# Edge counts and places by one-hot products on TensorE, and a record scatter on GpSimd that waits for a count of TensorE's steps

**Trace summary.** The page is one execution under the profiler, slowest core; times in us unless marked ns, Lnnn a source line. Parts: engine busy times, 40 slices in busy tenths (PEclk is TensorE's granted clock), DMA queues, the critical chain, the costliest instruction groups (busy, mean ns, idle before and its releaser), DMA issues. The chain is left out here.

```text
span 9253.5 us, 125569 instructions
## 1 busy us (share of the span) xinstructions
PE 4967.1 (54%) x41151; PEld 4291.7 (46%) x41153; DVE 3190.7 (34%) x5138; ACT 1771.3 (19%) x2505; POOL 3330.0 (36%) x3497
## 2 busy tenths in 40 slices
PE   0001111111111965554887677777777777777596
PEld 0001111111111942223887666667767667666396
DVE  7974000000000678882123233333333333333233
ACT  0100000000000047774000022222222222222142
POOL 0016677777777000000000044455545555544000
PEclk9995555555555999997898788898889898888697
DMA  1331211111111622125687522222222222223284
GB/s 44 137 138 38 43 33 28 30 31 29 29 29 29 134 81 92 83 97 206 253 341 287 188 73 75 74 77 76 76 74 78 76 78 79 76 75 68 54 231 120
DMA packets 909223, 892.68 MB, mean 96 GB/s; under 512 B 326321, under 2 KB 814287, under 8 KB 902806
## 3 DMA queue, kind: packets, MB, share of 16 engines
q1 hardware_dynamic: 796676, 725.60, 24.0%
q0 software_dynamic: 112464, 166.06, 6.9%
HBM read 708.64 MB, written 182.60 MB: 96 GB/s over the span
## 5 line engine op out<-in xcount | busy, mean ns | idle before, releaser
L1809 POOL DMA_INDIRECT edge_mlp_b_rows<-b_table,edge_mlp_recs x1664 | 1625.7, 977 | 3899.8 <-DMA edge_mlp_recs<-out_records 3347.3
L1034 POOL DMA_INDIRECT out_records<-nodes_scatter_recs,nodes_scatter_rows x1650 | 1604.4, 972 | 630.5 <-issue 627.0
L1169 PE MATMUL sums_p_sum<-sums_attr,sums_hot 128*128 128x122 f32 x3328 | 586.2, 301 | 1861.3 <-issue 1793.2
L1169 PEld LDWEIGHTS sums_p_sum<-sums_attr,sums_hot 128*128 128x128 f32 x3328 | 520.1, 218 | 1927.7 <-issue 1927.7
L1863 PE MATMUL edge_mlp_p_pre<-edge_mlp_hot_t,edge_mlp_a_blk 128*128 128x128 f32 x3328 | 785.7, 324 | 403.8 <-DVE edge_mlp_hot_t L1932 229.4
L1136 DVE TENSOR_TENSOR sums_hot<-sums_p_iota,near_of_item 128x1024 f32<-128x1024 f32 x208 | 254.3, 1224 | 2128.1 <-remote 1862.8
L1932 DVE CAST edge_mlp_hot_t<-edge_mlp_p_turned 128x512 f32<-128x512 bf16 x416 | 287.7, 692 | 1966.4 <-remote 987.5
L1863 PEld LDWEIGHTS edge_mlp_p_pre<-edge_mlp_hot_t,edge_mlp_a_blk 128*128 128x128 f32 x3328 | 609.2, 228 | 451.1 <-DVE edge_mlp_hot_t L1932 234.5
L1832 PE MATMUL edge_mlp_p_m<-edge_mlp_w,edge_mlp_h 128*128 128x128 f32 x3328 | 656.1, 321 | 293.3 <-ACT edge_mlp_h L1893 276.4
L1864 PE MATMUL edge_mlp_p_pre<-c_ident,edge_mlp_b_rows 128*128 128x128 f32 x3328 | 748.1, 312 | 0.0
L1832 PEld LDWEIGHTS edge_mlp_p_m<-edge_mlp_w,edge_mlp_h 128*128 128x128 f32 x3328 | 548.4, 207 | 358.4 <-ACT edge_mlp_h L1893 314.5
(11 more groups left out here) (447 smaller groups left out, 6731.2 us busy)
## 6 DMA issues: line engine op xcount, KB each, us to landing
sum_x_tiles<-edge_counts SPq DMA_DIRECT2D x168, 768.0 KB, 6.2
edge_mlp_a_blk<-a_table SPq DMA_DIRECT2D x1664, 64.0 KB
edge_counts<-build_plane SPq DMA_DIRECT2D x28, 3136.0 KB, 8.8
sum_z_tiles<-edge_counts SPq DMA_DIRECT2D x49, 1792.0 KB, 8.8
sum_y_tiles<-edge_counts SPq DMA_DIRECT2D x84, 768.0 KB, 6.2
sums_attr<-in_edge_attr SPq DMA_DIRECT2D x100, 512.0 KB
sum_x_tiles<-edge_counts SPq DMA_DIRECT2D x56, 832.0 KB, 6.2
out_records<-place_padding SPq DMA_DIRECT2D x104, 256.0 KB
```

The source lines that it names most:

```text
L1034: pool.indirect_dma_start(out=out_rec, out_offset=bass.IndirectOffsetOnAxis(ap=rows[s][:, c:c + 1], axis=0), in_=recs[s][:, c], in_offset= ...
L1169: mm = pe.matmul(flat[:, ds(sums[c], FULL_W)], hot[s][:, c], attr[:, lo + n * BATCH + c], start=False, stop=True, skip_group_check=True)
L1809: pool.indirect_dma_start(out=b_rows[s][:, c], out_offset=None, in_=b_tab, in_offset=bass.IndirectOffsetOnAxis(ap=recs[s][:, c, FE + 1:FE ...
```

**Timings so far.**

| | us |
|---|---|
| median of 3 runs (9253.48 to 9292.34) | 9262.18 |
| the profiled execution | 9255.12 |
| its span, first to last instruction | 9253.5 |
| PE busy | 4967.1 (54%) |
| DVE busy | 3190.7 (34%) |
| POOL busy | 3330.0 (36%) |
| ACT busy | 1771.3 (19%) |
| mean granted clock of TensorE, share of full speed | 0.785 |

**Reference program.**

```python
x = _layernorm(x + gin(x, ...))        # two GIN convolutions: segment_sum(x[src], dst), twice
x = _layernorm(x + segment_sum(x[src] + x[dst] + edge_attr_64, dst))
x = _layernorm(x + edge_mlp_layer(x, ...))   # per edge: silu(silu([x[row], x[col], attr16, w/5] @ ew1 + eb1) @ ew2 + eb2)
                                             # summed by row = src, then a node MLP
x = _layernorm(x + gcn_like(x, ...))   # messages of x[row], x[col], summed by row = src
```

**Patch.**

- **Count.** `count_out` no longer compares with one block at a time. For 14 pieces of 120 columns (RANKED; the last is filled up with a block number that no block has) VectorE makes a one-hot of 49 blocks by 120 columns in one operation (`block_hots`, 5,880 elements to a partition, bf16), and PE multiplies it with a matrix of ones in 12 strips of 10 columns (490 wide), all into one bank of PSUM. One reduce turns 490 sums into 49.
- **Place.** `place_out` does without `position_step`. For each of the 14 pieces VectorE makes the one-hot again, adds it up in pairs (2,940 elements) and in fours (1,470), runs one scan over these, and keeps the sums of earlier pieces in `rest` and `behind`; PE builds each edge's place in PSUM from 48 matmuls with 490 columns to a piece; VectorE takes it out with three reduces (max over 49 blocks, up to 1,960 elements each). The records are assembled in 22 pieces of 75 columns instead of 11 of 150.
- **Scatter.** A semaphore `beats` is raised by PE: once for each 32 items of `edge_sums` (52 times), each 16 items of `build_counts` (150) and each plane of `in_pass` (28 a pass). POOL looks at it at the 1st, 7th, 13th and 19th scatter of each piece, a mark: at mark m, counted from 0 over all pieces, it waits until beats has come to m - 11. There are 264 marks. The first 12 wait for nothing, which are the 75 scatters ahead of the gathers.

```diff
 SC = 25
+MARKS = (0, 6, 12, 18)
+LEAD = 11
 PIECES = EC // SC
-WIDE = 150
+WIDE = 75
+RANKED = 120
+RANK_W = -(-EC // RANKED) * RANKED
+STRIP = 512 // NB
+QUAD = RANKED // 4
...
+    def block_hots(self, dve, k, to, j):
+        pairs = self.far_blk[:, j * RANKED:(j + 1) * RANKED].rearrange("p (q e) -> p q e", e=2)
+        return dve.tensor_tensor(to.rearrange("p b (q e) -> p b q e", e=2), bc(k["iota_wide"][0:EP, 0:NB], 2, RANKED // 2),
+                                 bc(pairs, 1, NB), ALU.is_equal)
...
@@ count_out, TensorE @@
-            pe.matmul(p_off[0:EP, 0:NB], k["before"][0:EP, 0:EP], count[:], start=True, stop=True)
-            pe.matmul(p_tot[:, 0:NB], k["ones"][0:EP, :], count[:], start=True, stop=True).then_inc(summed, 1)
+            for j in range(pieces):
+                pe.wait_ge(hots_made, j + 1)
+                for g in range(strips):
+                    mm = pe.matmul(p_tot, ones_b[:], hots[j % 2][:, :, g * STRIP:(g + 1) * STRIP], start=j == 0 and g == 0,
+                                   stop=j == pieces - 1 and g == strips - 1)
+                mm.then_inc(hots_used, 1)
...
@@ count_out, VectorE @@
-            for b in steps(dve, NB):
-                dve.tensor_scalar(a.eq[:], a.blk["out"][:], k["iota"][0:EP, ds(b, 1)], 0.0, ALU.is_equal, ALU.add,
-                                  accum_out=count[:, ds(b, 1)]).then_inc(chain, 1)
+            for j in range(pieces):
+                if j >= 2:
+                    dve.wait_ge(hots_used, j - 1)
+                a.block_hots(dve, k, hots[j % 2][:], j).then_inc(hots_made, 1)
...
@@ place_out, TensorE, for each set of up to four strips @@
+                pe.wait_ge(ranks_asked, j + 1)
+                if n >= 2:
+                    pe.wait_ge(taken, n - 1)
...
+                for g in strip:
+                    pe.matmul(to[g - strip[0]], back[:], hots[h][:, :, g * STRIP:(g + 1) * STRIP], start=True, stop=False)
+                for g in strip:
+                    at = g * STRIP % QUAD
+                    pe.matmul(to[g - strip[0]], spread[0:EP, 0:EP], along[:, :, at:at + STRIP], start=False, stop=False)
...
+                mm.then_inc(ranked, 1)
...
@@ place_out, VectorE @@
-            for b in steps(dve, NB):
-                position_step(dve, a, a.iota, a.blk["out"], a.offset["out"], b, chain, 0)
...
+                        dve.wait_ge(ranked, n + 1)
...
+                        dve.tensor_reduce(to.rearrange("p (g c) -> p g c", c=STRIP),
+                                          p_rank[n % 2][0:EP, 0:w, 0:NB * STRIP].rearrange("p g (b c) -> p g c b", c=STRIP),
+                                          AX_X, ALU.max).then_inc(taken, 1)
...
+            for j in range(parts):
+                h = j % 2
+                step(a.block_hots(dve, k, hots[h][:], j))
+                step(dve.tensor_tensor(pairs[h][:], hots[h][:, :, 0:2 * QUAD], hots[h][:, :, 2 * QUAD:], ALU.add))
+                step(dve.tensor_tensor(fours[:], pairs[h][:, :, 0:QUAD], pairs[h][:, :, QUAD:], ALU.add))
+                step(dve.tensor_tensor_scan(runs[h][:, 1:1 + NB * QUAD], fours[:].rearrange("p b c -> p (b c)"),
+                                            k["zeros"][0:EP, 0:1].to_broadcast([EP, NB * QUAD]), 0.0, ALU.add, ALU.add))
+                step(dve.tensor_tensor(rest[h][0:EP], behind[:], runs[h][:, 0:NB * QUAD:QUAD], ALU.subtract))
+                dve.tensor_tensor(behind[:], rest[h][0:EP], runs[h][:, QUAD:1 + NB * QUAD:QUAD], ALU.add).then_inc(ranks_asked, 1)
+                if j > 0:
+                    take(j - 1)
...
@@ scatter_records, GpSimd @@
             for c in range(SC):
+                if c in MARKS:
+                    ahead = i * (3 * len(MARKS)) + (s * len(MARKS) + MARKS.index(c) - LEAD)
+                    if not isinstance(ahead, int) or ahead > 0:
+                        pool.wait_ge(beats, ahead)
+                        turnstile(pool, k["gate"], s, passed)
                 pool.indirect_dma_start(
...
@@ edge_sums, TensorE @@
+                            if c == 0 and n == 0 and u % 2 == 1:
+                                mm.then_inc(k["beats"], 1)
...
@@ build_counts, TensorE @@
+                    if s % 2 == 1:
+                        pe.sem_inc(k["beats"], 1)
...
@@ in_pass, TensorE @@
+                                if r == 0 and d == 0:
+                                    mm.then_inc(k["beats"], 1)
```

More of the change, by code:

```diff
@@ L331, in count_out @@
         sb, ps, sem, sems = st.sb, st.ps, st.sem, st.sems
[L332 removed]
+        hots = [sb(f"hots{h}", [EP, NB, RANKED], BF16) for h in range(2)]
+        ones_b, total = sb("ones_b", [EP, P], BF16), sb("total", [P, NB])
         whole, whole_i = sb("whole", [P, NB]), sb("whole_i", [P, NB], I32)
@@ L928, in place_out, with in_sets @@
         recs = [sb(f"recs{s}", [EP, WIDE, OUT_REC]) for s in range(2)]
+        hots = [sb(f"hots{h}", [EP, NB, RANKED], BF16) for h in range(2)]
+        pairs = [sb(f"pairs{h}", [EP, NB, 2 * QUAD], BF16) for h in range(2)]
+        fours, minus = sb("fours", [EP, NB, QUAD], BF16), sb("minus", [EP, EP], BF16)
+        runs = [sb(f"runs{h}", [EP, 1 + NB * QUAD], FP16) for h in range(2)]
+        rest, behind = [sb(f"rest{h}", [P, NB], FP16) for h in range(2)], sb("behind", [EP, NB])
+        spread, mask, back = sb("spread", [P, P], FP16), sb("mask", [EP, EP]), sb("back", [EP, EP], BF16)
+        p_rank = [ps(f"p_rank{h}", [P, BY, 512]) for h in range(2)]
+        ranks_asked, ranked, taken = sem("ranks_asked"), sem("ranked"), sem("taken")
         pad_set, prefilled, chain, spare_set = sem("pad_set"), sem("prefilled"), sem("chain"), sem("spare_set")
         cleared, attr_in, made, stored = sem("cleared"), *([sem(f"{n}{s}") for s in range(2)] for n in ("attr_in", "made", "stored"))
-        pieces = EC // WIDE
+        pieces, parts, strips = EC // WIDE, RANK_W // RANKED, RANKED // STRIP
+        sets = -(-strips // BY)
         lines = lin_rec.rearrange("(p c) w -> p c w", p=P)
         block = st.block()
+        def in_sets():
+            for j in range(parts):
+                for u in range(sets):
+                    yield j, j * sets + u, range(u * BY, min(strips, (u + 1) * BY))
         @block.sync
@@ new lines, in _ @@
+            for j in range(parts):
+                h = j % 2
[8 more added lines that the diff above has]
+                    take(j - 1)
+                dve.wait_ge(ranks_asked, j + 1)
@@ L1000, in _ @@
+            take(parts - 1)
+            dve.wait_ge(taken, parts * sets)
             row = a.row[0:EP]
             dve.wait_ge(spare_set, 1)
-            step(dve.tensor_copy(a.ints[:], a.pos[:]))
+            step(dve.tensor_scalar(a.ints[:], a.pos[:, 0:EC], -float(APART + 1), None, ALU.add))
             step(dve.tensor_scalar(row, a.ints[:], P - 1, None, ALU.bitwise_and))
```

82 lines of the change are left out of this document (57 added, 25 removed).

**Predicted.** The prediction took the scatter on POOL, holding TensorE from 930 to 3,019 us, as the bound. From 9,255 it took 60 (count), 57 (place), 70 (end of the plan) and 639 (paced scatter): 8,430 us, range 7,500 to 9,300.

**Effect.** New time over old: 0.861, so faster.

The changed kernel takes 7,978 us (median of 4 runs, 7,966.82 to 7,993.54) against 9,262 before: a ratio of 0.861, 95% interval 0.858 to 0.864. It is faster by 1,284 us; forecast were 8,430 us in a range of 7,500 to 9,300. The profiled execution has a span of 7,991.8 us.

What follows compares the result with a forecast made beforehand.

Steps and rivals of the forecast that it cites:

- The bound: Stretch from 930 to 3,019 us belongs to the scatter; without it, edge sums to end take 1,976 us, not 3,975.
- Count, place, end of the plan: Stages ahead of the edge sums: gains of 60, 57 and 70 us.
- The bound of -195: Place: lower end of its gain, if each store and load wait were as long for half a piece.
- h: Edge sums to sum_y: time TensorE is held with nothing queued at each of 252 marks, 5.0 us, 1,260 in all.
- the tail: After each burst of scatters: what PE has ended is told only about 1.2 us after the burst.
- The first rival: Short hold, h below 3: scatter itself bounds edge sums and counts, 8.2 us a beat; 7,550 us in all; chance 0.22.
- The clock: Edge sums and the two sums: lower granted clock would cost 230 and some 200 us; 100 taken.
- The slow release: Rival: PE takes 8.6 us to come free at each mark, h 16.8, time 11,400 us; chance 0.14.
- Serial: Rival: h between 7 and 8.6, TensorE and scatter take turns as before, 8,930 to 9,300 us; chance 0.14.
- The slow assembly: Rival in the place: assembling records in halves is slow, 195 us longer, 8,681 in all; within the forecast's range.
- Groups of six with pauses: Sign of being right: scatters in groups of six or seven with pauses, from about 800 to past 4,400 us.
- POOL without pauses in the counts: Sign of being wrong: in the new trace, POOL runs through the counts without pauses.

Runs made afterwards that it cites:

- the addition: Changed kernel with 1,048 waits in the counts going by the larger of the loaded number and one, as in all follow-up kernels; 7,831 us, ratio 0.859.
- e5: Changed kernel with the addition, scatters after the first round and their loads left out; edge sums to end of sum_y 2,031 us, with the scatter 2,931.
- e6: Changed kernel with the addition, VectorE making one-hots at most two batches ahead instead of four and six; 7,909 us, ratio 0.866.
- e2: Kernel before with the addition and the scatter's pacing alone, without the new count and place; 8,009 us, ratio 0.879.
- the one of 25: A burst in the changed kernel with the addition and one mark to a piece instead of four, 25 scatters each; 8,415 us, ratio 0.921.

**Why the prediction came out as it did.**

**The bound.** The scatter, not TensorE's work, held the stretch to 3,019 us: right. Without it the stretch is 1,976 us by the prediction's sum, and 2,031 with the addition's 60 in e5.

**Count, place, end of the plan.** Forecast 187 us, measured 199 to the first matmul of the edge sums. The one-hot was taken at 3.3 us and took 3.21, the pairs 1.7 and 1.69, the scan 3.3 and 3.22, the reduce 2.85 and 2.19. That SP's chain ends the place was right, and so was that halved pieces cost little: the assembly took 290 us (103 to 393) against 265, as forecast; the wait for a store fell from 15.6 us to 8.0, in the ratio of the bytes. The bound of -195 supposed a store's wait as long for half a piece; it halved.

**The step that failed is h.** It was 5.0 us and 100 us for the clock, together 1,360; it measured 3.6, together 916. The difference of 444 is nearly the whole distance from 8,430 to 7,978 (452). The forecast's mechanism, a hold for each burst, stands; its size was off in two ways. The first is when the hold begins. I let a burst be free for 3.3 us, and of the other 4.9 and the tail took off 1.1 for what is queued. A stretch of the edge sums in the changed kernel shows what happens:

```profile
906.47 0.97 POOL L1129 DMA_INDIRECT out_records<-nodes_scatter_recs,nodes_scatter_rows  x1 [2.10 <-remote]
...
906.64 9.24 PE L1264 MATMUL sums_p_sum<-sums_attr,sums_hot 128*128 128x122 f32 x64 [0.34 <-issue]
...
912.83 0.97 POOL L1129 DMA_INDIRECT out_records<-nodes_scatter_recs,nodes_scatter_rows  x1 [0.30 <-issue]
915.24 4.62 DVE L1231 TENSOR_TENSOR sums_hot<-sums_p_iota,near_of_item 128x1024 f32<-128x1024 f32 x4 [3.94 <-PE sums_p_sum L1264]
915.95 0.97 POOL L1129 DMA_INDIRECT out_records<-nodes_scatter_recs,nodes_scatter_rows  x1 [2.16 <-remote]
...
916.13 6.73 PE L1264 MATMUL sums_p_sum<-sums_attr,sums_hot 128*128 128x122 f32 x58 [0.24 <-issue]
...
922.32 0.96 POOL L1129 DMA_INDIRECT out_records<-nodes_scatter_recs,nodes_scatter_rows  x1 [0.30 <-issue]
...
924.71 1.22 DVE L1231 TENSOR_TENSOR sums_hot<-sums_p_iota,near_of_item 128x1024 f32<-128x1024 f32 x1 [4.85 <-remote]
```

The burst that begins at 906.47 ends at 913.8, and TensorE makes 64 matmuls without a break in 9.2 us; in the next, 58 in 6.7 of 7.3 us. It works on one-hots that VectorE made ahead: there are four buffers, 64 matmuls, just the work of one beat. I had read that depth as a reason to take h no lower; with two buffers (e6) h in the edge sums is 4.5, near the 5.0. What came right is the tail: the last scatter ends at 923.28 and VectorE is told at 924.71, 1.4 us later, where 1.2 was taken from the edge MLP.

The second is that in the counts a mark is no burst of its own. A beat there is 5.8 us of work, a mark's scatters 8.2 us. GpSimd's scatters, where a run begins, in its middle, at its end, and at the next one's start:

```profile
2003.74 0.97 POOL L1129 DMA_INDIRECT out_records<-nodes_scatter_recs,nodes_scatter_rows  x1 [5.87 <-PEq L1397]
...
2013.30 1.00 POOL L1129 DMA_INDIRECT out_records<-nodes_scatter_recs,nodes_scatter_rows  x1 [0.17 <-issue]
...
2027.31 0.97 POOL L1129 DMA_INDIRECT out_records<-nodes_scatter_recs,nodes_scatter_rows  x1 [0.30 <-issue]
2032.20 0.96 POOL L1129 DMA_INDIRECT out_records<-nodes_scatter_recs,nodes_scatter_rows  x1 [3.92 <-PEq L1397]
```

The windows of this run (its first 7.5 us, its rest, the pause), and POOL's waits in the window of the counts:

```profile
2003.74:2011.24 7.50, 4.38 (x25) 2.14 (x22) 6.64 (x6) 5.69 (x8) 5.80 (x6) 1.00 0.05 11
2011.24:2028.28 17.04, 7.81 (x24) 2.27 (x22) 4.78 (x4) 4.86 (x6) 13.39 (x15) 0.65 0.14 37
2028.28:2032.20 3.92, 0.77 (x3) 0.35 (x3) 1.22 (x2) 1.23 (x2) 0.00 (x1) 0.50 0.02 4
```

```profile
POOL out_records L1129 <- PEq L1397: 261.3, 58, 10.2
POOL out_records L1129 <- issue: 258.2, 851, 1.8
```

19 scatters, three marks, run without a pause; of the 52 runs in the window 44 are of 18 or 19. On the mean of 40 of these TensorE makes 22 matmuls in the first 7.5 us, 18 in the 16.4 us that follow, and 8 in the 5.6 us until the next run: three beats in 29.4 us, where three free beats take 17.5. What it does in the free part has released the run's later marks by the time GpSimd comes to them, so the pacing cuts bursts of six in the edge sums and the two sums only. The hold is there all the same, some 4 us a mark: TensorE waits for no semaphore that GpSimd raises, and without the scatters the counts are 573 us shorter (e5). The first rival had the counts at 8.2 us a beat since "the scatter itself becomes the bound". On the average a beat takes 9.7 us, 8.2 and 1.5, which looks like that; but the scatter can bound these stages only by holding TensorE, and with no hold they would not wait for it. Its 7,550 is about as far below as the forecast is above. That the counts came out between 1,500 and 1,800 us as forecast is in part luck, since the bursts of six that were priced don't occur there.

**The clock.** The granted clock was 0.94 in the edge sums and 0.86 to 0.90 in the sums, near the 0.97 and 0.95 of before, so little of the 100 us can lie there. In the counts it was 0.67, and a matmul took 0.43 us instead of 0.36 (means of their records), while VectorE and ScalarE wait for TensorE's results. What the clock costs there lies in the 3.8 us a mark; no run shows it apart.

**The rivals.** The slow release (8.6 us after the last scatter) doesn't come at each mark: TensorE is at full pace 2.3 us after the burst of six shown above, 3.8 after the one of 25. In these three cases it grows with the length of the run of scatters. "Serial", an h of 7 and more, falls with the 2.9 to 3.8 that e5 gives by stage. The slow assembly falls with the 290 us. That the pacing brings the gain of the stretch is shown by e2, and that what is left is the scatter's by e5.

**Signs named beforehand.** Groups of six with pauses, from 496 to 3,570 us: right as groups in the edge sums and the two sums, not in the counts; the end earlier than the 4,400 forecast. "POOL without pauses in the counts" was named as a sign of being wrong, and comes true halfway: two marks of three have no pause. The edge sums were to take 650 to 750 us and took 518; the counts 1,500 to 1,800, and took 1,554 (to ScalarE's last move); one-hots in pairs came as three or four in a row, since there are four buffers.

**What to carry to other kernels.**

Where two engines get in each other's way only after some microseconds, cut the one's work into bursts shorter than what the other has made ahead, and let the other's progress release them; then see in the trace that the bursts are the ones you wrote. Where a burst is longer than the work that it rides on, several run together (here three marks in the counts); shorter bursts, and fewer of them in that stage, give 0.834 where the changed kernel gives 0.859. Count the buffers in the code before pricing a stall: the depth of four that was there to be read would have set h in the edge sums. And when something is slow beside something else, put other work in that one's place: memsets and plain DMAs instead of the scatter excluded two of three causes.

**What the runs showed of the hardware.**

Indirect DMAs from GpSimd, issued without a pause, let TensorE end about one instruction for each of them (2.60 us a pair of weight load and matmul, against 0.117 free). Plain DMAs from the same queue, issued every 0.6 us, and memsets, don't (0.117 and 0.113 us). The effect needs a run-up, 7.5 us of full pace at the start of the burst of 25 that is shown, and a while to end: full pace comes 2.3 us after six, 3.8 after 25 and 8.6 after 1,575, in the one stretch shown of each. The rule of the Trainium skill that the prediction weighed ("SBUF — State Buffer", section "Who interferes with whom") holds for memsets and plain DMAs here, and doesn't for the indirect ones.
